# Attention scores on 99 rows of bf16, and three steps of the pipeline moved

## The chip, the cores and the metric

The kernel runs on one core of a Trainium2 chip. The metric is the device time of the whole kernel in microseconds, here the median of three runs.

## The reference

A macaron block over 8 sequences of 256 tokens, width 256: half a feed-forward layer, attention, half a feed-forward layer, all in fp32.

```python
x = x + 0.5 * ffn(layernorm(x))
x = x + attn(layernorm(x))          # 16 heads of 16, ALiBi bias, causal
x = x + 0.5 * ffn(layernorm(x))     # the same weights again

# ffn: Wg, Wu [2048, 256] and Wd [256, 2048] come as 4-bit codes with scales
out = (gelu_tanh(xt @ Wg.T) * (xt @ Wu.T)) @ Wd.T
# attn
scores = einsum(q, k) / 4 + bias[head, key]      # then the causal mask
p = softmax(scores); ctx = p @ v
out = ctx @ Wout.T + b_out
```

## The kernel before

**Precision by parts.** An fp32 operand is split into a high part (fp32r, made by a ScalarE copy) and a low part (the difference, made by VectorE), and a product is three matmuls: high times high, low weight times high, high times low. `product` (L759) does so for the gate, up and Q and K projections, `down` (L795 to L798) for the down product, L838 and L944 for V and the output projection.

**Tiles and super-steps.** The tokens are 4 tiles of 512. They go through the first feed-forward layer (f = 0 to 3) and the second (f = 4 to 7). A tile has 16 values of n (128 of the 2048 hidden columns each). Each n is `gate`, `up` (12 matmuls of 512 columns), ScalarE's gelu, VectorE's `inter` (gelu times up), the high copy `inter_high` (L410, ScalarE), the low part `inter_low` (L598, VectorE), and `down` one n later (12 matmuls of 256 columns into the banks ACC). A super-step u holds two values of n; four super-steps are a batch step c, which runs from -4 to 11; two batch steps are a tile, f = 2 + c // 2.

**Attention beside it.** Batch step c also carries attention of batch c, and the preparation of batches c + 1 and c + 2: statistics and `normalise_att` (c + 2), `transpose_att` and `y_high_att`, `y_low_att` in u = 1, `qk_project(c + 2, 0)` (Q) in u = 3, `v_project(c + 1)` and `qk_project(c + 1, 1)` (K) in u = 0, and the end of batch c - 1: `transpose_ctx` and `out_project` in u = 2, `add_attention` in u = 3. All of this shares one PSUM bank, MISC.

**Scores.** ScalarE writes the high part of Q or K with its bias to HL (`qk_high`), VectorE the low part (`qk_low`). SyncE's DMAs (`stack_rows`) copy 16-row slices of HL into the stacks QS and KS, [128, 2, 8 pairs, 256] in fp32r: the even head of a pair has rows 0 to 47 (high, high, low against high, low, high), rows 48 to 51 for the ALiBi bias and the row maxima; the odd head has the same from row 64 on. `scores` (for the maxima) and `scores_t` (transposed, for the exponentials) each do one pair of heads: per head a matmul with 256 and one with 128 columns over the 50 or 52 rows, and then a mask matmul per head. Both write the two banks SCORE. The maxima (`maxima`, L627 and L628) are negated and split in `negative_max`, transposed on TensorE (L881), copied by ScalarE (`max_copy`) and sent by DMA into rows 50 and 51 of the Q stack (`max_rows`). `exps` (L448) and `p_high` (L455) on ScalarE and `p_low` on VectorE or GpSimd make the two fp16 parts of the probabilities, `values` multiplies them with V in three bf16 parts, `context` sums the three parts (L650), takes reciprocals (L652) and writes the scaled context `cx` (L657).

**What sets the order.** Each engine works its queue in the order written by hand in the loops `for c in STEPS: for u in range(4)`. Semaphores tie the queues together. Three waits matter below:

- `context` for the first quarter of a batch waits for `ct_ready`, that is for the transposes of the previous batch's context in u = 2, since they read `cx`.
- `transpose_att` waits for `yn_a` (the normalised tokens) and for `qk_lo`.
- `gate` with n = 0 waits for `yl_done`: both halves of the next tile's `yT`, high and low. The halves come from `transpose_y` into the banks GATE and UP, the second only after the last `inter`. `down(f, 0)` waits for `x_done`, since it overwrites the accumulator that `x_update` reads.

At the end of a tile TensorE's queue is:

```python
if odd and u == 3 and f + 1 < 2 * TILES:
    pe.wait_ge(inter_done, NT * (f + 1))
    transpose_y(f + 1, 1, UP)
if batch(c):
    scores_t(c, 2 * u + 1, maxed)
if odd and u == 3:
    down(f, NT - 1)
```

Of the kernel before, what the change touches and what calls it, by code (L numbers as in the profile page):

```python
# [47 lines left out]
def macaron_kernel(nc, x, gate_pk, gate_sc, up_pk, up_sc, down_pk, down_sc, wqkv, bqk, bv, wout, bout, aux, out):  # L48
    ctx = ExitStack()
    with ctx:  # L50
# [42 lines left out]
        mx = sb("mx", [P, 2, 2, 2, HALF], F32)  # L93
        NM = sb("NM", [P, 2, 2, 2, 2, HALF], F32)
# [5 lines left out]
        HL = sb("HL", [P, 2, 2, S], F32R)  # L100
# [4 lines left out]
        auxr, _ = place("auxr", [P, S], F32R, e)  # L105
# [5 lines left out]
        MT = sb("MT", [16, S], F32R)  # L111
# [3 lines left out]
        QS, e = place("QS", [P, 2, PAIRS, S], F32R, region)  # L115
        KS, end = place("KS", [P, 2, PAIRS, S], F32R, e)
# [52 lines left out]
        qk_hi = sem("qk_hi")  # L169
        qk_lo = sem("qk_lo")  # L170
# [66 lines left out]
        def _(sp):  # L237
            xv = x.rearrange("b (s p) d -> p (b s) d", p=P)
            ov = out.rearrange("b (s p) d -> p (b s) d", p=P)
            for r, (w, c) in enumerate(ROUNDS):  # L240
# [11 lines left out]
                if r == 4:  # L252
# [5 lines left out]
                    sp.dma_start(auxs[:], aux.rearrange("r h s -> (r h) s")).then_inc(wa_in, 16)  # L258
# [4 lines left out]
            for a in range(2):  # L263
                for b in range(2):
                    sp.dma_start(KS[64 * a + 48:64 * a + 52, b].bitcast(F32),
                                 auxr[32 * a:32 * a + 32].bitcast(F32)).then_inc(aux_st, 16)
                    sp.dma_start(QS[64 * a + 48:64 * a + 50, b].bitcast(F32),
                                 auxr[64 + 16 * a:80 + 16 * a].bitcast(F32)).then_inc(aux_st, 16)

            def stack_rows(j, t):  # L270
                for part, done in ((0, qk_hi), (1, qk_lo)):
                    sp.wait_ge(done, 2 * (2 * j + t) + 2)
                    for g, which in enumerate(((0, 0, 1), (0, 1, 0))[t]):
                        for a in range(2):
                            if which == part:
                                row = 64 * a + HD * g
                                sp.dma_start((QS, KS)[t][row:row + HD, j % 2].bitcast(F32),
                                             HL[:, a, part, :].bitcast(F32)).then_inc(stk[t], 16)

            def max_rows(c, hf):  # L280
                sp.wait_ge(mt_copied, 2 * c + hf + 1)
                for a in range(2):
                    sp.dma_start(QS[64 * a + 50:64 * a + 52, c % 2, HALF * hf:HALF * hf + HALF, :].bitcast(F32),
                                 MT[8 * a:8 * a + 8, :].bitcast(F32)).then_inc(m_rows, 16)

# [786 lines left out]
```

## Time and profile before

| | |
|---|---|
| median of 3 runs | 767.25 us (766.0 to 767.82) |
| the profiled execution | 767.6 us, its span 765.8 us |
| TensorE busy | 721.6 us, 94% |
| VectorE busy | 436.7 us, 57% |
| ScalarE busy | 415.0 us, 54% |
| GpSimd busy | 138.2 us, 18% |
| granted TensorE clock | 1.000 |

The span is the time from the first to the last instruction. Matmuls are pipelined: the duration shown for one includes its way through the array, so the cost of a matmul in a stream is the distance from its start to the next one's.

### The profile page before, as it was taken

How to read it: one execution, taken by the hardware profiler on the slowest of the kernel's cores; microseconds unless marked ns; L12 is line 12 of the kernel's file. 1: busy time of each engine (PE TensorE's matmuls, PEld its weight loads, DVE VectorE, ACT ScalarE, POOL GpSimd, SP SyncE). 2: the span in 40 equal slices, each digit the busy share in tenths (PEclk: the TensorE clock that was granted, in tenths of full speed). 3: DMA queues.
4: the chain of work that ended last, by engine and by line, in shares of the span. 5: the costliest groups of instructions: out<-in, count | busy, mean ns of one | idle time of the engine just before them, and what ended most of it. 6: DMA issues, size and time to landing. Idle time of an engine off the chain costs nothing.

```text
span 765.8 us, 13062 instructions
## 1 busy us (share of the span) xinstructions
PE 721.6 (94%) x5152; PEld 610.3 (80%) x5152; DVE 436.7 (57%) x861; ACT 415.0 (54%) x606; POOL 138.2 (18%) x126
## 2 busy tenths in 40 slices
PE   2898899999999999999899999999999999999997
PEld 1677788888788788788788788788788888888886
DVE  7788743565655666565666565666556453344333
ACT  2444433324777677677677677677676762223331
POOL 4434200110213213113213113212221110000000
PEclk9999999999999999999999999999999999999999
DMA  6421001402303203203203204103300000000000
GB/s 219 158 83 56 6 7 31 52 1 43 44 2 60 26 2 58 28 1 63 24 1 59 27 1 65 22 1 62 52 2 1 2 29 1 0 1 28 1 1 27
DMA packets 23011, 25.80 MB, mean 34 GB/s; under 512 B 2408, under 2 KB 19624, under 8 KB 22952
## 3 DMA queue, kind: packets, MB, share of 16 engines
q1 hardware_dynamic: 22952, 24.98, 16.7%
q8 instruction: 41, 0.67, 0.4%
q14 instruction: 18, 0.15, 0.1%
HBM read 9.83 MB, written 2.10 MB: 16 GB/s over the span
## 4 chain that ended last, share of the span: by engine, by line
PE 83%; DVE 11%; issue 2%; ACT 2%; DMA 1%; POOL 1%; DVEq 0%; SPq 0%
PE ps L759 43%; PE ps L795 7%; PE ps L798 7%; PE ps L797 7%; PE ps L901 3%; PE ps L896 3%; PE ps L921 3%; PE ps L862 2%; PE ps L857 2%; DVE dT L577 2%; DVE T L594 2%; PE ps L944 2%; DVE il L598 2%; PE ps L838 2%; DVE yn L563 1%
## 5 line engine op out<-in xcount | busy, mean ns | idle before, releaser
L759 PE MATMUL ps<-yT,WG 128*128 128x512 f32 x768 | 204.6, 402 | 3.2 <-issue 1.7
L759 PE MATMUL ps<-yT,WU 128*128 128x512 f32 x768 | 201.4, 398 | 0.5 <-DVE T L594 0.5
L795 PE MATMUL ps<-WD,ih 128*128 128x256 f32 x512 | 149.3, 292 | 17.8 <-DVE il L598 17.8
L759 PEld LDWEIGHTS ps<-yT,WU 128*128 128x128 f32 x768 | 142.0, 189 | 30.0 <-DVE T L594 1.0
L410 ACT ACTIVATE ih<-T 128x512 fp32r<-128x512 f32 x128 | 81.1, 633 | 151.8 <-DVE T L594 151.8
L759 PEld LDWEIGHTS ps<-yT,WG 128*128 128x128 f32 x768 | 136.0, 189 | 27.9 <-ACT T L406 2.2
L594 DVE TENSOR_TENSOR T<-ps,T 128x512 f32<-128x512 f32 x128 | 88.1, 688 | 119.9 <-PE ps L759 115.8
L406 ACT ACTIVATE T<-ps 128x512 f32<-128x512 f32 x128 | 76.6, 599 | 142.7 <-PE ps L759 142.3
L798 PE MATMUL ps<-WD,il 128*128 128x256 f32 x512 | 144.1, 281 | 0.0
L797 PE MATMUL ps<-WD,ih 128*128 128x256 f32 x512 | 143.8, 281 | 0.0
L598 DVE TENSOR_TENSOR il<-T,ih 128x512 fp32r<-128x512 f32 x128 | 91.8, 717 | 52.0 <-ACT ih L410 51.8
L795 PEld LDWEIGHTS ps<-WD,ih 128*128 128x128 f32 x512 | 96.3, 188 | 25.7 <-issue 22.1
L797 PEld LDWEIGHTS ps<-WD,ih 128*128 128x128 f32 x512 | 97.0, 190 | 2.7
L798 PEld LDWEIGHTS ps<-WD,il 128*128 128x128 f32 x512 | 96.0, 188 | 0.0
L359 POOL TENSOR_TENSOR Pl<-Pf,Ph 128x768 f16<-128x768 f32 x32 | 54.2, 1695 | 210.9 <-ACT Ph L455 210.9
L627 DVE TENSOR_REDUCE mx<-ps 128x2 f32<-128x512 f32 x64 | 44.1, 689 | 51.2 <-PE ps L862 50.5
L448 ACT ACTIVATE Pf<-ps,shift 128x768 f32<-128x768 f32 x64 | 57.6, 901 | 11.5 <-PE ps L901 11.1
L455 ACT ACTIVATE Ph<-Pf 128x768 f16<-128x768 f32 x64 | 54.1, 846 | 6.0 <-ACT Pf L448 0.4
L406 ACT ACT_TABLE_LOAD x33 | 42.3, 1283 | 0.6
L488 ACT ACT_TABLE_LOAD x32 | 41.1, 1283 | 0.6
L657 DVE TENSOR_TENSOR cx<-cs,rc 128x128 f32<-128x128 f32 x32 | 9.4, 293 | 41.0 <-PE ps L934 38.4
L644 DVE TENSOR_TENSOR Pl<-Pf,Ph 128x768 f16<-128x768 f32 x32 | 30.4, 949 | 1.8 <-ACT Ph L455 1.8
(96 smaller groups left out, 793.4 us busy)
## 6 DMA issues: line engine op xcount, KB each, us to landing
QS<-HL SPq DMA_DIRECT2D x48, 128.0 KB, 4.3
KS<-HL SPq DMA_DIRECT2D x48, 128.0 KB, 4.6
out<-X SPq DMA_DIRECT2D x8, 256.0 KB, 2.3
X<-in_x SPq DMA_DIRECT2D x1, 1536.0 KB, 9.8
pk<-in_gate_pk SPq DMA_DIRECT2D x4, 256.0 KB, 2.9
sc<-in_gate_sc SPq DMA_DIRECT2D x4, 256.0 KB, 2.9
pk<-in_up_pk SPq DMA_DIRECT2D x4, 256.0 KB, 2.9
sc<-in_up_sc SPq DMA_DIRECT2D x4, 256.0 KB, 3.3
```

The source lines that it names most:

```text
L359: pool.tensor_tensor(Pl[:, p % 2], Pf[:, p % 2], Ph[:, p % 2], ALU.subtract).then_inc(pl_pool, 1)
L406: act.activation(T[:, N % 2, :], ps[:, GATE, :], ACT.Gelu_apprx_tanh).then_inc(gelu_done, 1)
L410: act.activation(ih[:, N % 2, :], T[:, N % 2, :], ACT.Copy).then_inc(hi_done, 1)
L448: act.activation(Pf[:, p % 2], ps[:, SCORE:SCORE + 2, 0:384], ACT.Exp, bias=shift[:, 0:1]).then_inc(exp_done, 1)
L455: act.activation(Ph[:, p % 2], Pf[:, p % 2], ACT.Copy).then_inc(ph_done, 1)
L594: dve.tensor_tensor(T[:, N % 2, :], ps[:, UP, :], T[:, N % 2, :], ALU.mult).then_inc(inter_done, 1)
L598: dve.tensor_tensor(il[:, N % 2, :], T[:, N % 2, :], ih[:, N % 2, :].bitcast(F32), ALU.subtract).then_inc(lo_done, 1)
L627: dve.tensor_reduce(mx[:, hf, 1, :, pp], ps[:, SCORE:SCORE + 2, 0:256], AX.X, ALU.max)
L759: mm = pe.matmul(out, w[:, a, kt, col], b(kt), start=(kt == 0 and j == 0), stop=(kt == KT - 1 and j == 2))
L795: pe.matmul(o, ih[:, N % 2, tok], WD[:, n, 0, :], start=(n == 0 and s % 2 == 0), stop=False, skip_group_check=True)
L797: pe.matmul(o, ih[:, N % 2, tok], WD[:, n, 1, :], start=False, stop=False, skip_group_check=True)
L798: mm = pe.matmul(o, il[:, N % 2, tok], WD[:, n, 0, :], start=False, stop=(n == NT - 1), skip_group_check=True)
```

## The change

It has four parts.

1. **Scores in bf16.** Q and K are split into three bf16 parts (`qk_high`, then VectorE's `qk_remainder`, which writes the rest back to PSUM, then ScalarE's `qk_middle`, then VectorE's `qk_low`). A head's stack is now 6 x 16 rows of products of parts, 3 rows of bias and 3 of maxima, 99 or 102 rows in all, and the two heads of a pair lie beside each other in the free dimension. The four score matmuls of a pair become full-height bf16 matmuls. The maxima are split in three as well, and their transposes are bf16 matmuls.
2. **ScalarE's order.** The first exponential of a super-step precedes `inter_high(N + 1)`, and at a tile's end `y_high(f + 1, 0)` does too.
3. **VectorE's order.** `context` is split: the scaling of a batch's first quarter goes to u = 2. `normalise_att` moves from u = 1 to the end of u = 0, `x_update` behind `inter(N)`, statistics and normalisation of the next tile to the end of their super-steps.
4. **The last down product of a tile** runs in the first super-step of the next tile.

```diff
-        HL = sb("HL", [P, 2, 2, S], F32R)
+        HL = sb("HL", [P, 3, 2, S], BF16)
-        QS, e = place("QS", [P, 2, PAIRS, S], F32R, region)
-        KS, end = place("KS", [P, 2, PAIRS, S], F32R, e)
+        QS, e = place("QS", [P, 2, PAIRS, 2, S], BF16, region)
+        KS, end = place("KS", [P, 2, PAIRS, 2, S], BF16, e)
...
             def stack_rows(j, t):
-                for part, done in ((0, qk_hi), (1, qk_lo)):
-                    sp.wait_ge(done, 2 * (2 * j + t) + 2)
-                    for g, which in enumerate(((0, 0, 1), (0, 1, 0))[t]):
-                        for a in range(2):
-                            if which == part:
-                                row = 64 * a + HD * g
-                                sp.dma_start((QS, KS)[t][row:row + HD, j % 2].bitcast(F32),
-                                             HL[:, a, part, :].bitcast(F32)).then_inc(stk[t], 16)
+                for part, done, n in ((0, qk_hi, 2), (1, qk_mid, 1), (2, qk_lo, 1)):
+                    sp.wait_ge(done, n * (2 * j + t + 1))
+                    for g, which in enumerate(((0, 0, 1, 0, 2, 1), (0, 1, 0, 2, 0, 1))[t]):
+                        if which == part:
+                            sp.dma_start((QS, KS)[t][HD * g:HD * g + HD, j % 2], HL[:, part]).then_inc(stk[t], 16)
...
+            def qk_middle(j, t):
+                act.wait_ge(qk_rest, 2 * (2 * j + t) + 2)
+                act.activation(HL[:, 1].rearrange("p a s -> p (a s)"), ps[:, MISC, :], ACT.Copy).then_inc(qk_mid, 1)
...
                     if u == 3 and batch(c + 2):
                         qk_high(c + 2, 0)
+                        qk_middle(c + 2, 0)
...
-                    inter_high(N + 1)
                     if last:
                         y_high(f + 1, 0, GATE)
                     if batch(c):
                         exps(c, 2 * u)
+                    inter_high(N + 1)
+                    if batch(c):
                         p_high(c, 2 * u)
...
                         exps(c, 2 * u + 1)
                         p_high(c, 2 * u + 1)
+                    if u == 0 and batch(c + 1):
+                        qk_middle(c + 1, 1)
...
-            def qk_low(j, t):
+            def qk_remainder(j, t):
                 q = 2 * j + t
                 for a in range(2):
                     dve.wait_ge(qk_hi, 2 * q + 2)
+                    part = ps[:, MISC, S * a:S * a + S]
+                    dve.scalar_tensor_tensor(out=part, in0=part, scalar=bqk_s[:, 2 * t + a:2 * t + a + 1],
+                                             in1=HL[:, 0, a, :], op0=ALU.add, op1=ALU.subtract).then_inc(qk_rest, 1)
+
+            def qk_low(j, t):
+                dve.wait_ge(qk_mid, 2 * j + t + 1)
+                dve.tensor_tensor(HL[:, 2].rearrange("p a s -> p (a s)"), ps[:, MISC, :],
+                                  HL[:, 1].rearrange("p a s -> p (a s)"), ALU.subtract).then_inc(qk_lo, 1)
...
-                    if u == 0 and not odd and f > 0:
-                        x_update(f - 1)
...
+                    if u == 1 and batch(c + 1):
+                        qk_low(c + 1, 1)
...
                     inter(N)
+                    if u == 0 and not odd and f > 0:
+                        x_update(f - 1)
...
-                        qk_low(c + 2, 0)
-                    if u == 1 and batch(c + 2):
-                        normalise_att(c + 2)
+                        qk_remainder(c + 2, 0)
+                    if u == 2 and batch(c):
+                        context_scaled(c, 0)
...
+                    if u == 3 and batch(c + 2):
+                        qk_low(c + 2, 0)
                     inter(N + 1)
...
+                    k, q = value_pairs(c, u)
+                    if batch(k):
+                        context_sums(k, q // 2)
+                        if u != 1:
+                            context_scaled(k, q // 2)
+                    inter_low(N + 1)
                     if last:
                         y_low(f + 1, 0, GATE)
...
+                    if u == 0 and batch(c + 2):
+                        normalise_att(c + 2)
+                    if u == 1 and odd and f + 1 < 2 * TILES:
+                        stats(f + 1)
+                    if u == 2 and odd and f + 1 < 2 * TILES:
+                        normalise(f + 1)
                     if u == 0 and batch(c + 1):
-                        qk_low(c + 1, 1)
+                        qk_remainder(c + 1, 1)
...
                 for a in range(2):
-                    r = slice(64 * a, 64 * a + 50)
-                    pe.matmul(ps[:, SCORE + a, 0:256], QS[r, b, p, P:2 * P], KS[r, b, p, 0:2 * P], start=True, stop=False,
-                              skip_group_check=True)
-                    pe.matmul(ps[:, SCORE + a, 256:384], QS[r, b, p, 0:P], KS[r, b, p, 0:P], start=False, stop=False,
+                    r = slice(0, 6 * HD + 3)
+                    pe.matmul(ps[:, SCORE + a, 0:256], QS[r, b, p, a, P:2 * P], KS[r, b, p, a, 0:2 * P], start=True,
+                              stop=False, skip_group_check=True)
+                    pe.matmul(ps[:, SCORE + a, 256:384], QS[r, b, p, a, 0:P], KS[r, b, p, a, 0:P], start=False, stop=False,
                               skip_group_check=True)
...
                     if n0 > 0:
                         down(f, n0 - 1)
+                    elif f > 0:
+                        down(f - 1, NT - 1)
...
-                    if odd and u == 3:
-                        down(f, NT - 1)
+            down(2 * TILES - 1, NT - 1)
```

`negative_max` has four small instructions instead of two, `max_rows` one DMA instead of two, and the bias rows come with four DMAs instead of eight.

## Rows read from the trace of the kernel before

**Rows 1.** The page, part 1: busy us, share of the span, instructions of each engine.

```profile
PE 721.6 (94%) x5152; PEld 610.3 (80%) x5152; DVE 436.7 (57%) x861; ACT 415.0 (54%) x606; POOL 138.2 (18%) x126
```

**Rows 2.** Windows: busy us of the engines in stretches (us from the start), clock, DMA.

```profile
388.70:404.70 16.00, 16.00 (x133) 13.98 (x132) 9.33 (x19) 11.91 (x18) 3.63 (x2) 1.00 0.01 2
...
404.70:417.90 13.20, 13.20 (x111) 11.06 (x109) 8.95 (x19) 7.90 (x12) 3.92 (x4) 1.00 0.45 61
```

**Rows 3.** The chain that ended last: start, us on the chain, what, how many.

```profile
404.84 1.39 PE ps L759 x6
...
406.23 0.32 PE ps L857 x2
...
406.93 1.39 PE ps L759 x6
...
408.32 1.44 PE ps L838 x12
...
413.22 0.62 PE ps L921 x24
...
430.67 0.22 PE ps L881 x2
```

**Rows 4.** Timeline of TensorE around one `scores` block: start, us, what.

```profile
406.16 0.39 PE L857 MATMUL ps<-KS,QS 50*128 50x256 f32 x2
...
406.38 0.23 PE L859 MATMUL ps<-KS,QS 50*128 50x128 f32 x2
...
406.54 0.39 PE L862 MATMUL ps<-mask,identb 128*128 128x256 bf16 x2
...
406.69 1.64 PE L759 MATMUL ps<-yT,WU 128*128 128x512 f32 x6
```

**Rows 5.** Groups by line with forms kept apart: busy us, mean ns of one.

```profile
L857 PE MATMUL ps<-KS,QS 50*128 50x256 f32 x128 | 24.9, 383 | 0.0
```

**Rows 6.** Timelines of TensorE and VectorE, u = 2 of batch step 4.

```profile
434.90 0.60 PE L934 MATMUL ps<-ident,cx 128*128 128x128 f32 x4
...
435.54 0.29 DVE L657 TENSOR_TENSOR cx<-cs,rc 128x128 f32<-128x128 f32 x1 [5.71 <-PE ps L934]
...
436.58 0.36 PE L795 MATMUL ps<-WD,ih 128*128 128x256 f32 x1 [1.08 <-DVE il L598]
```

**Rows 7.** Timeline of TensorE, u = 1 of batch step 4.

```profile
423.48 1.62 PE L759 MATMUL ps<-yT,WG 128*128 128x512 f32 x6
...
425.81 0.71 PE L808 MATMUL ps<-ident,yn 128*128 128x128 f32 x4 [0.72 <-DVE yn L563]
```

**Rows 8.** Timelines of TensorE, ScalarE and VectorE at a tile boundary with attention.

```profile
400.32 0.37 PE L795 MATMUL ps<-WD,ih 128*128 128x256 f32 x1
...
400.61 0.91 ACT L448 ACTIVATE Pf<-ps,shift 128x768 f32<-128x768 f32 x1
...
402.74 0.60 ACT L390 ACTIVATE yT<-ps 128x512 fp32r<-128x512 f32 x1
...
403.37 0.69 DVE L546 TENSOR_TENSOR yT<-ps,yT 128x512 fp32r<-128x512 f32 x1 [0.40 <-ACT yT L390]
...
404.68 1.55 PE L759 MATMUL ps<-yT,WG 128*128 128x512 f32 x6
```

**Rows 9.** Timeline at a tile boundary without attention.

```profile
691.81 0.68 DVE L546 TENSOR_TENSOR yT<-ps,yT 128x512 fp32r<-128x512 f32 x1
...
692.04 0.36 PE L795 MATMUL ps<-WD,ih 128*128 128x256 f32 x1 [0.95 <-DVE il L598]
```

**Rows 10.** Timeline of VectorE, u = 0 of batch step 4.

```profile
404.88 1.29 DVE L606 SCALAR_TENSOR_TENSOR X<-ps,X 128x512 f32<-128x512 f32 x2 [0.81 <-PE ps L798]
...
409.37 0.74 DVE L552 BATCH_NORM_STATS2 st6a<-X 128x6 f32<-128x256 f32 x2
...
410.25 0.66 DVE L598 TENSOR_TENSOR il<-T,ih 128x512 fp32r<-128x512 f32 x1
...
411.43 0.68 DVE L627 TENSOR_REDUCE mx<-ps 128x2 f32<-128x512 f32 x1
```

More of the change, by code:

```diff
@@ L104, in macaron_kernel @@
         auxs, e = place("auxs", [P, S], F32, cursor[0] - 2 * 2 * 384 * 4)
-        auxr, _ = place("auxr", [P, S], F32R, e)
+        auxr, _ = place("auxr", [P, S], BF16, e)
         Ph = sb("Ph", [P, 2, 2, 384], F16)
@@ L169, in macaron_kernel @@
         qk_hi = sem("qk_hi")
+        qk_rest = sem("qk_rest")
+        qk_mid = sem("qk_mid")
         qk_lo = sem("qk_lo")
@@ L644, in p_low, with context_sums @@
                 dve.tensor_tensor(Pl[:, p % 2], Pf[:, p % 2], Ph[:, p % 2], ALU.subtract).then_inc(pl_dve, 1)
-            def context(c, qq):
+            def context_sums(c, qq):
                 k = QUARTERS * c + qq
                 dve.wait_ge(pv_done, 2 * k + 2)
+                if k > 0:
+                    dve.wait_ge(cx_done, k)
                 o = ps[:, VALUE, 0:8 * VP].rearrange("p (g v) -> p g v", v=VP)
@@ L652, in context, with context_scaled @@
                 dve.reciprocal(rc[:], o[:, :, 3 * HD]).then_inc(rc_done, 1)
+            def context_scaled(c, qq):
+                k = QUARTERS * c + qq
                 if qq == 0 and c > 0:
@@ L724, in _ @@
                         y_low_att(c + 2)
+                    k, q = value_pairs(c, u)
[4 more added lines that the diff above has]
+                    inter_low(N + 1)
                     if last:
                         y_low(f + 1, 0, GATE)
-                    k, q = value_pairs(c, u)
-                    if batch(k):
-                        context(k, q // 2)
-                    inter_low(N + 1)
+                    if u == 0 and batch(c + 2):
[4 more added lines that the diff above has]
+                        normalise(f + 1)
                     if u == 0 and batch(c + 1):
-                        qk_low(c + 1, 1)
+                        qk_remainder(c + 1, 1)
                     if last:
@@ L875, in transpose_max @@
                 elif c <= 6:
-                    pe.wait_ge(qk_lo, 2 * (2 * (c + 1)) + 2)
+                    pe.wait_ge(qk_lo, 2 * (c + 1) + 1)
                 else:
                     pe.wait_ge(ax_done, c - 1)
-                pe.wait_ge(nm_done, 2 * k + 2)
+                pe.wait_ge(nm_done, 4 * k + 4)
                 for qt in range(2):
-                    mm = pe.transpose(ps[0:16, MISC, P * qt:P * qt + P],
-                                      NM[:, hf, qt].rearrange("p a l h -> p (a l h)"), ident[:, :])
+                    mm = pe.matmul(ps[0:24, MISC, P * qt:P * qt + P], NM[:, hf, qt].rearrange("p l h a -> p (l h a)"),
+                                   identb[:, :], start=(qt == 0), stop=True, skip_group_check=True)
                 mm.then_inc(mt_ready, 1)
@@ L894, in scores_t @@
                 for a in range(2):
-                    r = slice(64 * a, 64 * a + 52)
-                    pe.matmul(ps[:, SCORE + a, 128:384], KS[r, b, p, 0:P], QS[r, b, p, 0:2 * P], start=True, stop=False,
+                    r = slice(0, 6 * HD + 6)
+                    pe.matmul(ps[:, SCORE + a, 128:384], KS[r, b, p, a, 0:P], QS[r, b, p, a, 0:2 * P], start=True, stop=False,
                               skip_group_check=True)
-                    pe.matmul(ps[:, SCORE + a, 0:128], KS[r, b, p, P:2 * P], QS[r, b, p, P:2 * P], start=False, stop=False,
+                    pe.matmul(ps[:, SCORE + a, 0:128], KS[r, b, p, a, P:2 * P], QS[r, b, p, a, P:2 * P], start=False, stop=False,
                               skip_group_check=True)
@@ L1013, in _stack_constants @@
     bias = (pos[None, :] * slopes[:, None]).astype(np.float32)
-    hi = _bits12(bias)
-    lo = bias - hi
-    rows = np.ones((16, PAIRS, S), np.float32)
-    for a in range(2):
-        rows[4 * a] = hi[a::2]
-        rows[4 * a + 1] = lo[a::2]
+    rows = np.ones((6, H, S), np.float32)
+    for part in range(3):
+        rows[part] = _bits8(bias)
+        bias = bias - rows[part]
     return rows
```

68 lines of the change are left out of this document (31 added, 37 removed).

## The prediction

> **What bounds the kernel.** I read the page's busy shares first [rows 1]: TensorE has work in 94% of the span, VectorE in 57%, ScalarE in 54%. The windows by super-step [rows 2] say the same of the stage with attention: in the 13.2 us of batch step 4, u = 0, TensorE is busy throughout, while VectorE has 8.95 us and ScalarE 7.90 us of work. Before the tile boundary ScalarE reaches 11.91 of 16.0 us. TensorE's queue sets the time, its granted clock is 1.00 in both windows, and the other two engines cost only where TensorE waits for them. So I cost matmuls by the distance from start to start in the chain that ended last [rows 3], and then look in the timelines for TensorE's waits [rows 6 to 9].
>
> **Scores in bf16 on 99 rows.** A block of `scores` or `scores_t` is two 256-column and two 128-column matmuls on 50 or 52 rows, and two 256-column mask matmuls. The chain reaches the block at 406.23 and the next product at 406.93: 0.70 us [rows 3]. L857 has 128 matmuls, one for each head of a pair [rows 5]; so `scores` has 64 blocks, and `scores_t` as many. Inside [rows 4] the starts are 406.16 (256 columns, two heads), 406.38 (128 columns, two), 406.54 (masks), 406.69 (the next product). So the two heads' 256-column matmuls take 0.22 us together, 0.11 each, as in a queue, though they stand on different rows of the array. The first of them starts 1.48 us after a product that takes 1.39 us alone [rows 3, 8]: 0.09 us is lost on going in.
>
> The Trainium skill (TensorEngine Tiling, Key Properties) says that different row tiles execute in parallel, and that changing the tiling mode drains the engine. The 0.22 us for the pair speaks against the first here, the 0.09 us agrees with the second. By the parallel rule the change would give something up; that is rival C below. By the drain rule it wins the way in and the way out, and the sum would be the 0.57 us block's below, 1.3 us less.
>
> After it, the four score matmuls are full-width bf16 ones in one mode. A 256-column matmul costs 0.12 us (1.44 us for the 12 of L838; so two masks are 0.24), a 49-column one 0.62 / 24 = 0.026 us [rows 3]. Between these, 128 columns give about 0.06. Four: 0.36, and the masks 0.24: 0.60. By the old pair's own pace (0.11 and 0.055) it is 0.57. I take 0.58, a saving of 0.12 us: 128 x 0.12 = **-15.4 us**. Bounds: 0.14 each gives -18; if 128 columns cost the 0.11 us of the transposes of maxima (0.22 for two [rows 3]), four cost 0.46, the block 0.70, and nothing is won. The 16 pairs of transposes of maxima become bf16 matmuls of 128 columns, 0.22 to 0.12 us: **-1.6 us** (0 to -1.6).
>
> **The context's product later.** In u = 2 TensorE starts the four context transposes at 434.90, and the next matmul only at 436.58, against 0.45 us of work: 1.2 us lost [rows 6]. VectorE stood 5.71 us before L657 (`cx`), which waits for just those transposes, and the `inter_low` that the down product needs was behind it. Now only the sums stay in u = 1, and `context_scaled(c, 0)` runs in u = 2. The low part is then finished a whole product earlier. Seven batches have a predecessor: 7 x 1.2 = **-8.4 us** (the row is a typical one; -7 to -8.6).
>
> **The attention normalisation earlier.** In u = 1 the product begins at 423.48, directly behind a block, and should be through at 424.95 (0.08 + 1.39); the transposes start at 425.81, when VectorE's `yn` (L563) is done [rows 7]. Now `normalise_att` is at the end of u = 0. The transposes also wait for `qk_low(c + 1, 1)`, which moves into u = 1 behind the first maxima. Its chain is the last high copy of u = 0, then the middle copy, about 2.7 us into u = 1, then a 0.7 us subtraction: ready at 3.7 us; the transposes are due at 6.7 us. All 0.86 us go, for 8 batches: **-6.9 us** (-5 to -6.9).
>
> **The moved down product.** At the end of a tile two low parts are made in a row: transposes into UP, ScalarE `y_high` at 402.74, VectorE `y_low` at 403.37, ready 0.69 later [rows 8]. The first gate product of the next tile starts at 404.68, 0.6 us after this, because down product 15 (12 x 0.12 = 1.43 us) filled the time. Without it, only one score block covers the chain. `y_high(1)` also comes later: the high copy (0.63 us) is now behind the first exponential, on the road to it. The down product of n = 14 begins at 400.32; the exponential can't start before 400.6 then either. From it to `y_high(1)` are 2.13 us, to which the copy adds 0.54 (0.63 less an overlap) and gives back some 0.2 in which the next copy waited for the exponential: 403.1. With 0.63 to `y_low`, 0.69 for it and 0.14 to release TensorE the gate starts at 404.56, 0.12 earlier than now, and still has the 1.43 us to come: +1.31, and the 0.22 us that the last block and the transposes save there are hidden: about +1.5. Three such boundaries, and the fourth without a maxima's copy +1.2: +5.7 us. At the three tile ends without attention the down product waits 0.95 us for L598 and starts at 692.04, so the gate starts at 693.56. Now the second `y_low`, started at 691.81 [rows 9], releases the gate at 692.6: 0.96 earlier, and 1.43 to come: 3 x 0.47 = +1.4. Together **+7.1 us** (+3 if the copy is not on the road, +9). The move gains nothing of its own: it takes away work that covered a wait.
>
> **The accumulator's update behind it.** In u = 0 of an even step `x_update` [rows 10] now stands behind `inter(N)` and waits for the moved product. Gate 1.39, block, up 1.39, `v_project` 1.44 and down 1.43 end at 6.25 us; the update is released at 6.45. Then in VectorE's order 1.2 (update), 0.88 (statistics), 0.58 (`inter_low`), 0.60 (`v_add`) and about 1.0 (second maxima, a reduction of 0.69 and a shorter one) end at 10.75. TensorE asks for these maxima before the first transposed block, at 10.25 us, or 9.65 where there are no values. Three waits of 0.6 and one of 1.2: **+3.0 us** (0 to +6; the queue behind it holds nothing due earlier).
>
> **Costed at nothing.** Third part of Q and K: two VectorE and one ScalarE instruction more per projection (0.7 to 0.9 us). In u = 3 TensorE's projection ends at 4.8 us, the middle copy at about 8.1, when the second gate product ends, so the gelu behind it is not late. SyncE still issues six copies of 128 KB for each of Q and K. K's last one is issued near 4.5 us in u = 1 and lands some 5 us later, and the scores that need it stand 13.4 us in: 3 us of cover. One DMA for the maxima's rows in place of two, with a whole half-step to land. Four tiny instructions for the negative maxima instead of two (+0.4 us) stand before a transpose that is due over 2 us later. In u = 1 and 3 the copy behind the exponential makes the second exponential end just as TensorE comes to the next scores; at most 0.1 us x 15.
>
> **Sum.** -15.4 - 1.6 - 8.4 - 6.9 + 7.1 + 3.0 = -22.2 us. The profiled execution took 767.6 us (span 765.8 and 1.8 around it), 0.35 above the median of the runs: 745.4, said as **745 us**.
>
> **Rivals.**
> A, the forecast, 0.60: 738 to 752.
> B, the helpers become the bound, 0.22: with TensorE's step some 1.5 us shorter, VectorE (about 12.5 us of work in u = 0 with update, normalisation and remainder, of 15) and ScalarE answer late. If half of the -22.2 is given back as new waits: 756. For it: 11.91 us of ScalarE in the last window [rows 2]. Against: all chains above have cover in the other three super-steps.
> C, a full-width score matmul costs as much as the old pair, 0.04: the block would be 2 x (0.22 + 0.16) + 0.24 = 1.00, +0.30 instead of -0.12. That makes +38.4 in place of -15.4: 799 us, slower. Against: the pair needed as long as two in a row. That is what the skill's sentence on parallel tiles would give.
> D, the middle copy, 0.04: ScalarE stands before it until VectorE's remainder is written, and that is behind an `inter_low`. Should it in each of u = 0 and 3 hold the exponentials or gelu until TensorE waits 2 us, 16 x 2 = 32 us: 777, slower. It decides from 1.4 us per place (22.2 / 16). Against: ScalarE has over 3 us free per super-step [rows 2].
> E, the boundary stays covered and the block falls to 0.56, 0.10: -18 in place of -15.4 and +3 in place of the last two terms' +10: 736.
>
> **Numbers.** 0.2% (1.5 us) is what a measurement of this kernel can tell from no change. A and E are faster, C and D slower; of B, 0.04 lies at or beyond no change, half in each. So faster 0.88, same 0.02, slower 0.10. The range leaves out C, D and the far ends of B and E: 737 to 759.
>
> **What would show it.** In the profile after: blocks 0.56 to 0.60 from start to start; no wait before L808's and behind L934's transposes; VectorE's wait for L934 gone; a new wait of about 1.4 us before the first gate product of tiles 3 to 6, with `y_low` as its releaser; a wait of 0.6 us before the first transposed block in even steps, with the second maxima as its releaser. The prediction is wrong above all if 128 bf16 columns cost as much as 256, or if ScalarE rather than TensorE fills the super-step.

## The result and the profile after

The changed kernel takes 743.52 us (median of 4 runs, 743.09 to 745.48), the kernel before 767.17 us beside it: a ratio of 0.9698 (95% interval 0.9677 to 0.9719), 23.65 us less. Forecast were 745 us and 22.2 us less. The profiled execution's span fell from 765.8 to 741.4 us.

The page after, its part 1, to be held against [rows 1]:

```profile
PE 703.6 (95%) x5152; PEld 609.4 (82%) x5152; DVE 468.9 (63%) x909; ACT 416.5 (56%) x622; POOL 137.5 (19%) x126
```

TensorE still sets the time (95%). VectorE went from 436.7 to 468.9 us of work, and ScalarE stayed where it was (415.0 and 416.5 us).

The windows of the four super-steps of batch step 4. After the length stand the busy times of TensorE, its weight loads, VectorE, ScalarE and GpSimd, then the granted clock and the DMA traffic. First before (its u = 0 is the second line of [rows 2]), then after:

```profile
417.90:431.40 13.50, 12.78 (x105) 10.21 (x103) 8.76 (x17) 10.28 (x16) 1.61 (x3) 1.00 0.43 59
431.40:446.40 15.00, 13.92 (x115) 11.50 (x113) 8.06 (x16) 9.58 (x13) 4.00 (x3) 1.00 0.01 3
446.40:459.90 13.50, 13.50 (x113) 11.22 (x111) 7.95 (x17) 9.66 (x14) 0.44 (x2) 1.00 0.00 0
```

```profile
389.90:404.60 14.70, 14.24 (x120) 12.55 (x120) 9.89 (x21) 7.79 (x11) 3.44 (x5) 1.00 0.42 56
404.60:416.70 12.10, 12.10 (x105) 10.24 (x103) 9.85 (x20) 10.37 (x16) 2.02 (x2) 1.00 0.50 66
416.70:429.90 13.20, 13.20 (x116) 11.50 (x113) 7.65 (x16) 9.79 (x15) 3.79 (x3) 1.00 0.01 2
429.90:442.90 13.00, 13.00 (x113) 11.16 (x111) 9.01 (x20) 9.71 (x14) 0.70 (x1) 1.00 0.00 0
```

u = 0 grew from 13.2 to 14.7 us, since a down product of 1.43 us moved in and a wait came; u = 1 fell from 13.5 to 12.1, u = 2 from 15.0 to 13.2, u = 3 from 13.5 to 13.0. In u = 1, 2 and 3 TensorE is busy in the whole window: no wait is left there. In u = 0 it lacks 0.46 us.

The chain of work that ended last, at a `scores` block after [rows 3]:

```profile
391.50 0.13 PE ps L883
391.62 0.06 PE ps L885
391.68 0.11 PE ps L883
...
391.85 0.22 PE ps L888 x2
392.07 1.39 PE ps L785 x6
```

The block takes 0.57 us (391.50 to 392.07) where it took 0.70. The 256-column matmuls cost 0.11 to 0.13 us, those of 128 columns 0.06.

TensorE's waits over the whole span (who waited for whom, us, times, longest), two rows of the kernel before and then the changed one:

```profile
PE ps L795 <- DVE il L598: 17.8, 17, 1.4
...
PE ps L808 <- DVE yn L563: 5.5, 7, 1.1
```

```profile
PE ps L785 <- DVE yT L549: 8.4, 7, 1.5
PE ps L821 <- DVE il L601: 7.6, 8, 1.2
...
PE ps L922 <- DVE mx L636: 1.1, 1, 1.1
```

The wait for `y_low` at all seven tile ends is the new one, 0.95 to 1.5 us each where the forecast had about 1.4. That for `inter_low` (L601) has 8 cases left, where 17.8 us were before, and that for the normalised tokens (L808) is gone. Two timelines show the new waits. At the tile end before batch step 4 [rows 8]:

```profile
388.43 0.60 ACT L385 ACTIVATE yT<-ps 128x512 fp32r<-128x512 f32 x1
...
389.06 0.69 DVE L549 TENSOR_TENSOR yT<-ps,yT 128x512 fp32r<-128x512 f32 x1 [0.21 <-ACT yT L385]
...
389.90 1.60 PE L785 MATMUL ps<-yT,WG 128*128 128x512 f32 x6 [0.95 <-DVE yT L549]
```

In its u = 0, VectorE and TensorE [rows 10]:

```profile
396.36 1.29 DVE L609 SCALAR_TENSOR_TENSOR X<-ps,X 128x512 f32<-128x512 f32 x2 [1.77 <-PE ps L824]
...
399.62 0.68 DVE L635 TENSOR_REDUCE mx<-ps 128x2 f32<-128x512 f32 x1
```

```profile
400.74 0.27 PE L922 MATMUL ps<-QS,KS 102*128 102x256 bf16 x1 [0.46 <-issue]
```

The update starts 6.46 us after the gate product (forecast 6.45), and the first transposed block starts at 10.84 us, after the second maxima (forecast 10.75, with TensorE there at 10.25).

### The profile page after: what moved, and what is told of

Read it like the earlier page. It is cut to its first block, busy times and chain, and to the rows that moved or that the text cites. A ratio compares the mean times of both kernels' runs of the same rounds, so it can differ in the third digit from the quotient of the medians.

```text
span 741.4 us, 13137 instructions
## 1 busy us (share of the span) xinstructions
PE 703.6 (95%) x5152; PEld 609.4 (82%) x5152; DVE 468.9 (63%) x909; ACT 416.5 (56%) x622; POOL 137.5 (19%) x126
## 3 DMA queue, kind: packets, MB, share of 16 engines
q1 hardware_dynamic: 23122, 24.83, 17.8%
## 4 chain that ended last, share of the span: by engine, by line
PE 88%; DVE 8%; ACT 2%; issue 1%; DMA 1%; SPq 0%; DVEq 0%; ACTq 0%
PE ps L785 48%; PE ps L821 8%; PE ps L823 8%; PE ps L824 8%; PE ps L947 3%; DVE dT L580 2%; PE ps L922 2%; PE ps L883 2%; PE ps L888 2%; PE ps L927 2%; PE ps L970 2%; PE ps L864 2%; DVE wf L590 1%; PE ps L885 1%; PE ps L924 1%
## 5 line engine op out<-in xcount | busy, mean ns | idle before, releaser
L824 PE MATMUL ps<-WD,il 128*128 128x256 f32 x512 | 144.0, 281 | 0.0
L601 DVE TENSOR_TENSOR il<-T,ih 128x512 fp32r<-128x512 f32 x128 | 91.1, 712 | 80.2 <-ACT ih L405 79.9
L821 PEld LDWEIGHTS ps<-WD,ih 128*128 128x128 f32 x512 | 96.3, 188 | 13.9 <-issue 10.2
L824 PEld LDWEIGHTS ps<-WD,il 128*128 128x128 f32 x512 | 96.0, 187 | 0.0
L657 DVE TENSOR_TENSOR Pl<-Pf,Ph 128x768 f16<-128x768 f32 x32 | 35.2, 1100 | 1.5 <-ACT Ph L454 1.5
L922 PE MATMUL ps<-QS,KS 102*128 102x256 bf16 x128 | 28.2, 274 | 2.0 <-DVE mx L636 1.1
```

What stands on the lines that cost most here:

```text
L601: dve.tensor_tensor(il[:, N % 2, :], T[:, N % 2, :], ih[:, N % 2, :].bitcast(F32), ALU.subtract).then_inc(lo_done, 1)
L821: pe.matmul(o, ih[:, N % 2, tok], WD[:, n, 0, :], start=(n == 0 and s % 2 == 0), stop=False, skip_group_check=True)
L824: mm = pe.matmul(o, il[:, N % 2, tok], WD[:, n, 0, :], start=False, stop=(n == NT - 1), skip_group_check=True)
```

## The experiments

Each is compared with the kernel it was made from. The ratios are to the kernel before, each with its 95% interval.

### The tile ends: tail_back

```diff
+                    if u == 0 and not odd and f > 0:
+                        x_update(f - 1)
...
                     inter(N)
-                    if u == 0 and not odd and f > 0:
-                        x_update(f - 1)
...
                     if n0 > 0:
                         down(f, n0 - 1)
-                    elif f > 0:
-                        down(f - 1, NT - 1)
...
                         scores_t(c, 2 * u + 1, maxed)
-            down(2 * TILES - 1, NT - 1)
+                    if odd and u == 3:
+                        down(f, NT - 1)
```

> The changed kernel with down product 15 back at the end of its tile and x_update back at the head of its super-step. My theory: the move took cover from the low part of the next tile and made the second maxima late, so undoing it wins 1.36 x 3 + 1.3 at the tile ends with attention, 1.4 at those without, and 2.6 in u = 0: 743.5 - 9.4 = 734 us, and no wait for y_low before the first gate product. Rival: the down product at the end waits for its own low part once more and gives all of it back: 743 us.

Measured: 732.22 us, ratio 0.9536 (0.9523 to 0.9549), 11.3 us less than the changed kernel. The first two of TensorE's waits now:

```profile
PE ps L779 <- DVE yn L544: 13.1, 1, 13.1
PE ps L821 <- DVE il L601: 6.1, 6, 1.3
```

The other two of the list are at the start. The wait for `y_low` and that for the maxima (L922) are gone. The move of the down product, with the update behind it, was the change's loss: 11.3 us, where I expected 9.4.

The two traces say where. I measure a super-step from the start of its first gate product to the start of the next super-step's. From the ninth gate product (at about 57 us) to the end the two kernels differ by 12.1 us: 7.6 at the four tile ends with attention and in the super-steps behind them, 4.6 at the three without. The excess over the expectation is in the latter, for which it had 1.4. There the down product no longer waits for its own low part, even at the end of the tile: between 81 and 724 us tail_back has no wait for `inter_low`. In the kernel before there were such waits at 97.9 and at 692.04 us [rows 9], and the forecast had credited their end to the move. Other parts of the change end them too; which of them was not tested.

### The update's part of it: stats_later

```diff
                     inter(N)
...
-                    if u == 0 and batch(c + 2):
-                        stats_att(c + 2)
...
                     if batch(j):
                         maxima(j, p + 1)
+                    if u == 0 and batch(c + 2):
+                        stats_att(c + 2)
```

> The changed kernel with stats_att behind the second maxima. My theory: the wait before the first transposed block in u = 0 of even steps comes from VectorE's row x_update, stats_att, inter_low, v_add, maxima; with 0.88 us out of that row the waits of 1.38 (step 0) and 0.62 (steps 2 and 4) shrink to 0.5 and 0: 743.5 - 2.1 = 741.4 us. Rival: the values or the maxima's rows set that wait: 743.5 us.

Measured: 741.87 us, ratio 0.9659 (0.9645 to 0.9672), 1.65 us less, close to the expected 2.1. One wait for the maxima is left:

```profile
PE ps L922 <- DVE mx L636: 0.3, 1, 0.3
```

So VectorE's row of work behind the moved product set these waits, and the transposed block's other conditions did not.

### Columns as a mode: wide_max

```diff
-        NM = sb("NM", [P, 2, 2, 3, HALF, 2], BF16)
+        NMW = sb("NM", [P, 200], BF16)
+        NM = NMW[:, 0:96].rearrange("p (f q l h a) -> p f q l h a", f=2, q=2, l=3, h=HALF)
...
-                    mm = pe.matmul(ps[0:24, MISC, P * qt:P * qt + P], NM[:, hf, qt].rearrange("p l h a -> p (l h a)"),
+                    o = 48 * hf + 24 * qt
+                    mm = pe.matmul(ps[:, MISC, P * qt:P * qt + P], NMW[:, o:o + P],
```

NMW is set to zero once, and `negative_max` waits for all earlier transposes.

> The changed kernel with 128 stationary columns in the transposes of the negated maxima instead of 24 (104 of them unused; the matmul's columns and its use stay the same). In the changed kernel the first of them starts 0.21 us after the down matmul before it (before: 0.12) and the score matmul starts 0.15 after the second. My theory: the 24 columns are another tiling mode of the array, and going in and out costs 0.09 us each: 16 x 0.18 = 2.9 us less, 740.6 us, with starts 0.12 and 0.06 apart. Rival: it is the small bf16 load itself or the wait for VectorE: 743.5 us, the distances stay.

Measured: 742.91 us, ratio 0.9675 (0.9661 to 0.9688): 0.6 us less, which these intervals can't tell from nothing. But the timelines show the distances that were expected. First the changed kernel in u = 3 of batch step 3, then this one in its u = 1 (L824 and L829 are the last matmul of the down product):

```profile
387.23 0.28 PE L824 MATMUL ps<-WD,il 128*128 128x256 f32 x1
387.44 0.28 PE L907 MATMUL ps<-identb,NM 128*24 128x128 bf16 x2
```

```profile
360.71 0.28 PE L829 MATMUL ps<-WD,il 128*128 128x256 f32 x1
360.83 0.29 PE L913 MATMUL ps<-identb,NM 128*128 128x128 bf16 x2
360.96 0.28 PE L928 MATMUL ps<-QS,KS 102*128 102x256 bf16 x1
...
361.92 0.88 ACT L450 ACTIVATE Pf<-ps,shift 128x768 f32<-128x768 f32 x1
...
363.05 0.27 PE L888 MATMUL ps<-KS,QS 99*128 99x256 bf16 x1
```

The first transpose starts 0.12 us after the down matmul instead of 0.21, and the next score matmul 0.13 us after the first transpose, where it was 0.22 in u = 1 of the changed kernel (416.01 to 416.23). So about 0.18 us are saved in each of 16 places, 2.9 us in all, and the time did not follow. Three things in the traces stand against it:

- The next super-step's first scores now start at 363.05, when ScalarE's second exponential (361.92, 0.88 us) has ended. The super-steps u = 1 became 0.19 us shorter, but u = 2 of steps 1, 3 and 5 0.16 us longer (13.27 to 13.43). That ScalarE can stand on the road here was in the forecast as "at most 0.1 us x 15". tail_wide and tail_wide_exp below test it.
- Ten super-steps behind the attention, which hold the same matmuls in both kernels and no transposes of maxima, take 8.43 us instead of 8.37, 0.6 us in all. They do so in tail_wide and tail_wide_exp too. What makes them longer stays open; the larger NM also moves the buffers behind it.
- The start of the profiled execution was less lucky. Its first gate product starts at 16.9 us, that of the changed kernel at 15.9, since VectorE waited longer for the first packed weights. This start varies between 15.75 and 17.49 us over the 14 profiles here, and a difference of 1 us between two versions can come from it.

From 57 us on wide_max is 1.5 us shorter than the changed kernel.

### Rows as a mode: rows_38

```diff
-                    r = slice(0, 6 * HD + 3)
+                    r = slice(64, 6 * HD + 3)
...
-                    r = slice(0, 6 * HD + 6)
+                    r = slice(64, 6 * HD + 6)
```

> The changed kernel with the score matmuls on rows 64 to 98 or 101 only: it leaves out the first four of the six products of parts. Columns, types and all other instructions are the same. My theory: half-height matmuls are another mode, and a block costs 0.09 us more on going in and about 0.04 on coming out, as in the kernel before: block 0.57 to 0.70 us, 743.5 + 128 x 0.13 = 760 us. Rival: the old block's extra time came from fp32r, not from the rows: 743.5 us.

Measured: 764.78 us, ratio 0.9959 (0.9946 to 0.9973): 21.3 us more. A block in its timeline:

```profile
402.12 0.28 PE L883 MATMUL ps<-KS,QS 35*128 35x256 bf16 x1
402.25 0.22 PE L885 MATMUL ps<-KS,QS 35*128 35x128 bf16 x1
402.30 0.27 PE L883 MATMUL ps<-KS,QS 35*128 35x256 bf16 x1
402.41 0.22 PE L885 MATMUL ps<-KS,QS 35*128 35x128 bf16 x1
402.56 0.39 PE L888 MATMUL ps<-mask,identb 128*128 128x256 bf16 x2
402.71 1.62 PE L785 MATMUL ps<-yT,WU 128*128 128x512 f32 x6
```

The kernel leaves out four of the six products of parts, so only its times count. The four score matmuls keep their distances (0.13, 0.05, 0.11), but from the last of them to the masks are 0.15 us instead of 0.05, and the product before the block (400.56, 6 matmuls) is 1.56 us away instead of 1.44 (389.90 to 391.34). Over all blocks the medians are 0.148 instead of 0.056 on the way out, and, behind a down matmul, 0.21 instead of 0.12 on the way in. Both ways cost about 0.09 us each. In the old block, in fp32r, the way in behind a down matmul was 0.21 as well. The rival, that fp32r was slow, falls. I expected only 0.04 us on the way out, and so 760 us.

The same rows show what pairing the heads on different rows had been worth: in the old block the masks start 0.38 us after the first score matmul [rows 4], here 0.43 to 0.44 us. That is 0.05 us for two heads side by side, against 0.18 for the two transitions. The old block and this one differ in type too, so this price is a comparison and not an experiment.

The Trainium skill (TensorEngine Tiling, Key Properties) says that changing the tiling mode drains the engine. Both runs agree, for rows and for columns; the price of about 0.09 us each way is these runs'. It also says that different tiles can execute in parallel. In the kernel before the two heads' 256-column matmuls start 0.01 us apart, which agrees, but the next pair starts 0.22 us later, as after two in a row, and the gain was 0.05 us of 0.43.

### The parts apart: scores_only and order_only

scores_only has the bf16 scores and the three-part maxima, and puts back down product, update, context, normalisation, the next tile's statistics and ScalarE's order. order_only is the kernel before with all of these moves and fp32r scores. An excerpt of each, first against the changed kernel, then against the one before:

```diff
+                    if u == 1 and batch(c + 2):
+                        normalise_att(c + 2)
...
-                    if u == 0 and batch(c + 2):
-                        normalise_att(c + 2)
```

```diff
+                    k, q = value_pairs(c, u)
+                    if batch(k):
+                        context_sums(k, q // 2)
+                        if u != 1:
+                            context_scaled(k, q // 2)
...
-                    k, q = value_pairs(c, u)
-                    if batch(k):
-                        context(k, q // 2)
```

> The kernel before with the bf16 scores alone (all of ScalarE's, VectorE's and TensorE's order as before, apart from the places of the new remainder, middle and low steps). My theory: 128 blocks x 0.14 us less, and 16 transposes of maxima 0.09 us dearer: 767.2 - 17.9 + 1.4 = 750.7 us, with the waits before L808's and behind L934's transposes still there. Rival: the third part of Q and K makes new waits in the old order: 755 us or more.

> The kernel before with all the moves and its fp32r scores. My theory: -8.4 (context) - 6.9 (normalisation) + 7.1 (tile ends) + 2.6 (update behind the moved product) = 761.6 us. Rival: with the longer blocks ScalarE and VectorE have more time, so the tile ends cost less and it is 757 us.

Measured: scores_only 759.89 us, ratio 0.9898 (0.9884 to 0.9913), 7.6 us less than before and 9 us more than I expected; order_only 758.38 us, ratio 0.9881 (0.9867 to 0.9896), 9.1 us less. Apart they win 7.6 + 9.1 = 16.7 us, together 23.65. My expectation for scores_only failed, and its rival (755 us or more) came true. order_only is nearer to its rival (757 us) than to the 761.6 us of my theory. Two of TensorE's waits in scores_only:

```profile
PE ps L830 <- DVE yn L565: 10.6, 7, 1.6
...
PE ps L918 <- ACT Pf L447: 2.0, 4, 0.6
```

The first was 5.5 us before, the second is new. In u = 1 of batch step 4:

```profile
417.10 0.68 DVE L621 TENSOR_TENSOR HL<-ps,HL 128x512 bf16<-128x512 f32 x1
...
420.75 1.57 DVE L565 TENSOR_SCALAR yn<-X,mva,rstda 128x256 f32<-128x256 f32 x2
```

```profile
419.27 1.64 PE L781 MATMUL ps<-yT,WG 128*128 128x512 f32 x6
422.47 0.72 PE L830 MATMUL ps<-ident,yn 128*128 128x128 f32 x4 [1.56 <-DVE yn L565]
```

In the old order the low part of K (417.10) now stands ahead of `normalise_att` (420.75), and TensorE, faster by its two blocks, comes earlier. The transposes start 3.20 us after the gate product's start, not 2.33 as in [rows 7]: 1.7 us are lost, where 0.86 were. The four waits for `Pf` are new ones for ScalarE's exponential before transposed scores. So with the old order much of what the scores save on TensorE was turned into longer waits for VectorE and ScalarE. How much of this the third parts cause, and how much TensorE's earlier arrival alone, these runs do not separate.

### Two moves undone alone: norm_back, context_back, context_nt

```diff
+                    if u == 1 and batch(c + 2):
+                        normalise_att(c + 2)
...
-                    if u == 0 and batch(c + 2):
-                        normalise_att(c + 2)
```

> The changed kernel with normalise_att back in u = 1 behind inter_low. My theory: 0.86 us for each of 8 batches comes back: 743.5 + 6.9 = 750.4 us. Rival: VectorE has now the low part of K in u = 1 as well, so it comes later still: 755 us, more than 1.3 us a batch.

Measured: 757.69 us, ratio 0.9865 (0.9848 to 0.9881), 14.2 us more. The rival holds: u = 1 of batch step 4 takes 13.9 us instead of 12.1, for the reason just shown. Over the eight super-steps u = 1 it is 12.6 us: six of about 1.8, one of 1.5 and the first 0.3. The profiled execution has 1.6 us more from a stretch of low clock, told at the end. The one of its four runs with a mean granted clock of 1.00 took 756.39 us, which fits.

```diff
-                    if u == 2 and batch(c):
-                        context_scaled(c, 0)
...
-                        if u != 1:
-                            context_scaled(k, q // 2)
+                        context_scaled(k, q // 2)
```

> The changed kernel with the first quarter's scaled context back in u = 1. My theory: VectorE stands before it until the context transposes of u = 2, inter_low behind it is late, and 7 waits of 1.2 us come back: 743.5 + 8.4 = 752 us. Rival: they were hidden behind other waits: below 747 us.

Measured: 757.92 us, ratio 0.9874 (0.9859 to 0.9889), 14.4 us more, and not 8.4. Its timelines in u = 2 of batch step 3:

```profile
369.88 0.29 DVE L675 TENSOR_TENSOR cx<-cs,rc 128x128 f32<-128x128 f32 x1 [5.22 <-PE ps L957]
370.08 0.69 DVE L601 TENSOR_TENSOR il<-T,ih 128x512 fp32r<-128x512 f32 x1
370.69 1.40 DVE L531 BATCH_NORM_STATS2 st<-X 128x6 f32<-128x256 f32 x4
```

```profile
370.92 0.36 PE L818 MATMUL ps<-WD,ih 128*128 128x256 f32 x1 [1.08 <-DVE il L601]
...
373.33 0.28 PE L880 MATMUL ps<-KS,QS 99*128 99x256 bf16 x1 [0.74 <-DVE mx L636]
```

VectorE stands 5.22 us before `cx`, as before [rows 6]. What came on top: the next tile's statistics (370.69) are behind the late `inter_low` in the new order, so the maxima come late, and the scores at 373.33 wait for them. context_nt tests this by putting the next tile's statistics and normalisation back as well (the later calls are taken out):

```diff
...
                         qk_low(c + 2, 0)
+                    if u == 1 and odd and f + 1 < 2 * TILES:
+                        stats(f + 1)
+                    if u == 2 and odd and f + 1 < 2 * TILES:
+                        normalise(f + 1)
                     inter(N + 1)
```

> The scaled context back in u = 1 as in context_back (757.9 us), and the next tile's statistics and normalisation back before inter(N + 1). My theory: in odd steps the statistics stood behind the late inter_low, so the maxima came late as well (0.90 and 0.56 us of waits in 3 steps and 0.8 in one more); with them back those waits go: 757.9 - 4.5 = 753.4 us. Rival: the waits come from the late inter_low alone, or the statistics delay inter(N + 1): 757.9 us or more.

Measured: 754.95 us, ratio 0.9833 (0.9819 to 0.9846), 3.0 us less than context_back; the wait before the scores is gone from TensorE's list. By the traces, u = 2 of the steps gets 5.3 us back, and the earlier statistics cost 1.4 us elsewhere. This cause holds. The rest is 11.4 us against the changed kernel. The context's waits are 8.8 of it, in u = 2 of steps 1 to 7. Some 0.8 us lie in the last super-step of tile 0, 11.85 us long instead of 11.02, and 0.5 in others. The last 1.2 us are ahead of 57 us: the profiled execution started 0.8 us later, and the clock fell there once, as told at the end.

### ScalarE's order and the best version: exp_back, tail_wide, tail_wide_exp

```diff
+                    inter_high(N + 1)
                     if last:
                         y_high(f + 1, 0, GATE)
                     if batch(c):
                         exps(c, 2 * u)
-                    inter_high(N + 1)
-                    if batch(c):
                         p_high(c, 2 * u)
```

> The changed kernel with ScalarE's old order: the second high copy (and the first half of the next tile) before the first exponential. My theory: the copy fits before the exponential in any case, and behind it lies on the road to y_high at the tile ends: 0.34 x 4 = 1.4 us less, 742.1 us. Rival: the exponential comes later by the copy, and the second exponential with it, so the next scores wait: 745 us or more.

Measured: 743.66 us, ratio 0.9686 (0.9672 to 0.9700): no difference that the runs can show. From 57 us on its trace is 0.45 us shorter, 0.3 of it in u = 2 and none in u = 0. The copy behind the exponential is not what makes `y_high` late at the tile ends, as I had put it in the forecast. The timeline of exp_back there:

```profile
388.28 0.74 PE L778 MATMUL ps<-ident,yn 128*128 128x128 f32 x4
388.59 0.36 ACT L437 ACTIVATE MT<-ps 24x256 bf16<-24x256 f32 x1
...
389.06 0.60 ACT L385 ACTIVATE yT<-ps 128x512 fp32r<-128x512 f32 x1
```

The transposes into UP start at 388.28 and take 0.74 us; `y_high` (389.06) follows them, though ScalarE's copy of the maxima (388.59, 0.36 us) is through before. In the changed kernel too `y_high` starts 0.78 us after the transposes (387.65 to 388.43). The tile end is bound by TensorE's transposes, `y_high` and `y_low`, in either order.

tail_wide is tail_back with the wide transposes, tail_wide_exp is that with ScalarE's old order; their edits are those above.

> Down product 15 and x_update back, and 128 stationary columns for the maxima. My theory: the 0.18 us that each of 16 transposes saves is partly lost, since in u = 1 and 3 the next scores then wait for ScalarE's second exponential (0.15 of them): 732.2 - 1.2 = 731 us. Rival: the waits seen with the wide transposes alone came from the tile ends, and all 2.8 us are won: 729.4 us.

> As tail_wide, and ScalarE's old order. My theory: without the copy between the first and the second exponential ScalarE is in time for the next scores, and the whole 2.8 us of the transposes is won: 732.2 - 2.8 = 729.4 us, and the 0.15 us waits in u = 2 are gone. Rival: the old order makes the first exponential late, more than it wins: 732 us or more.

Measured: tail_wide 729.82 us, ratio 0.9506 (0.9493 to 0.9519), 2.4 us less than tail_back, between the two expectations. tail_wide_exp 728.07 us, ratio 0.9482 (0.9469 to 0.9495), another 1.75 us less and 4.15 below tail_back. That is more than the 2.8 us that I expected of the transposes.

The traces size the two steps from 57 us on: tail_wide is 2.1 us below tail_back, and tail_wide_exp another 1.5 us. All of the 1.5 us is in u = 2, where the scores waited for the second exponential. In steps 1, 3 and 5 this super-step takes 13.28 us in tail_back, 13.44 in tail_wide and 13.10 in tail_wide_exp. So the copy between the two exponentials cost something in tail_back already. ScalarE's old order is worth 0.45 us in the changed kernel and 1.5 us here; tail_back with that order alone was not run, so what the transposes add to it is not separated. The remaining 0.5 us of the 4.15 lie ahead of 57 us, in the start, which varies. The page and waits of tail_wide_exp:

```profile
PE 699.7 (96%) x5152; PEld 610.3 (84%) x5152; DVE 458.3 (63%) x909; ACT 420.8 (58%) x622; POOL 136.6 (19%) x127
```

```profile
PE ps L783 <- DVE yn L546: 12.6, 1, 12.6
PE ps L825 <- DVE il L603: 6.2, 6, 1.3
```

Of the waits that are left, 12.6 us are the start of the kernel; those for `inter_low` (6.2 us) are in the first tile, where the weights are unpacked, and at the end. This version takes 15.45 us less than the changed kernel and 5.2% less than the one before.

## Why the prediction was right, step by step

**The scores in bf16** (forecast -15.4): right in mechanism, somewhat small in size. The block is 0.57 us in the chain, not 0.58, against 0.70: 128 x 0.13 = -16.6 us. rows_38 shows that full-height rows alone are worth 21.3 us; the old block had its heads in pairs, which gave some of this back.

**The transposes of the maxima** (forecast -1.6): wrong in sign. The forecast took 0.12 us for the pair. It is 0.21 (387.44 to 387.65), as before, and the first transpose now follows the down matmul by 0.21 us, where it followed by 0.12. That is about +1.4 us (16 x 0.09). The 24 stationary columns are the cause: in wide_max, with 128, the way in is 0.12 us, and from the first transpose to the next score matmul are 0.13 us instead of 0.22.

**The context later** (-8.4): u = 2 fell by 1.8 us in the windows, of which the blocks are 4 x 0.13; the other 1.3 us for 7 batches is -9.1. VectorE's wait for the transposes is gone. Undoing it costs more (14.4 us) because other steps of the new order lean on it, the next tile's statistics above all.

**The normalisation earlier** (-6.9): u = 1 fell by 1.4 us, 0.5 of it the blocks: 0.9 x 8 = -7. Undone alone it costs 12.6 us in u = 1. The forecast's term was the price in the old kernel, not in the new one, where the low part of K stands in front of it.

**The moved down product and the update behind it** (+7.1 and +3.0): right in kind, too dear. Undone together in the changed kernel they give back 11.3 us. But the forecast's sum starts from the kernel before, and there the moves cost 7.9 us (table below). For the update, stats_later found the waits where the forecast had them, except in batch step 6, which has no statistics of a batch 8 in the row. The third part of the term, ScalarE's copy on the road, was wrong: exp_back changed nothing there, TensorE's own transposes are the bound. Without the copy the forecast would have said +3 for the tile ends. Taking it in brought the term near to what was measured, for a reason that does not hold.

**Costed at nothing**: the third parts of Q and K, the DMAs and the longer negative maxima are the releaser of no wait of TensorE in the changed kernel. In the old order they would not have been free: scores_only is 9 us above a sum that has them at nothing. The forecast did not see that this term hung on the order.

**Rivals**: C (a bf16 matmul as dear as the old pair) is refuted by the chain. D (ScalarE's middle copy) left no wait on TensorE. E's block is nearly there (0.57, it had 0.56), but its covered boundary is not: 8.4 us of waits for `y_low`. B, the helpers as the bound, did not come in the changed kernel, whose new waits are the two that the forecast named. It is what scores_only shows in the old order.

**The sum.** order_only makes the terms countable from the kernel before, by the super-steps from 57 us on. The scores are the changed kernel against order_only.

| term | forecast, us | by the traces, us |
|---|---|---|
| normalisation earlier, the super-steps u = 1 of steps -2 to 7 | -6.9 | -7.5 |
| context later, u = 2 of steps 1 to 7 | -8.4 | -9.3 |
| moved down product and update, with all other super-steps | +10.1 | +7.9 |
| scores and transposes of the maxima | -17.0 | -14.7 |
| sum | -22.2 | -23.6 |

Each term has its sign and comes within 2.3 us of its forecast. The largest errors, -2.2 us in the moved product and +2.3 in the scores with their transposes, cancel. That the sum is off by 1.4 us only is partly luck, and the gains are in part shared: taken from the kernel before, the scores alone win 8.0 us and the order then 15.6.

## What to carry to other kernels

Here a matmul on fewer rows or columns than the array has costs more than a full one, since the ones around it are full: look at the distances on both sides of it, not at its own duration. A product that ends a stage is cover for the engines that prepare the next; before it is moved, ask what is due in its time. Gains on the bounding engine and gains in the queues of the others do not simply add up: take the price of an order in the kernel where it will stand. And a difference of a microsecond between two versions may be their start: compare the same stretch in both traces.

## What was not expected of the hardware

- Going into and out of half-height matmuls (35 or 38 rows at row 64) cost about 0.09 us each way in bf16 as in fp32r; the same for 24 stationary columns in bf16, while 16 columns in an fp32 transpose cost nothing extra on the way in (0.12 us from start to start).
- Two heads' matmuls on different halves of the rows start within 0.01 us of each other, and yet the pair takes 0.22 us for 256 columns each [rows 4], the time of two in a row. The forecast's "as in a queue" is right for the time and not for the starts.
- Ten super-steps with the same matmuls took 8.43 us in the three kernels with the wider NM and 8.37 us in the others.
- TensorE's clock fell once before 31 us in seven of the 14 profiled executions, those of wide_max, exp_back, scores_only, context_nt, tail_back, tail_wide and tail_wide_exp, and not in that of the changed kernel or the one before. In wide_max the granted clock was 0.50 from 24 to 26 us, at 1.2 GHz, after two microseconds in which TensorE had been busy for 0.17. By it the first two super-steps together were 0.1 to 0.5 us longer.
- It fell once later, in norm_back's profiled execution: the mean granted clock was 0.66 in this window, so part of it at 1.2 GHz, and 1.00 in the next.

```profile
178.00:183.00 5.00, 4.36 (x16) 3.17 (x17) 1.04 (x2) 0.60 (x1) 0.00 (x0) 0.66 0.84 121
```

It is why the gate products there took longer: that super-step is 1.6 us longer than in the changed kernel. In the 18 us before (160 to 178) TensorE had been busy for 17.13 us. What made it fall stays open, here as in the first 31 us.
